# The four PSUM copies of the next group's turned inputs, moved from ScalarE to VectorE in the scan of a language-model tower

### What does this kernel compute?

```python
dt = jax.nn.softplus(jnp.einsum('blr,dr->bld', dt, W_dt) + b_dt)
A = -jnp.exp(A_log)
deltaA = jnp.exp(dt[..., None] * A)
deltaBu = dt[..., None] * Bm[:, :, None, :] * xconv[..., None]
def combine(c1, c2):
    a1, b1 = c1
    a2, b2 = c2
    return (a2 * a1, a2 * b1 + b2)
_, h = jax.lax.associative_scan(combine, (deltaA, deltaBu), axis=1)
y = jnp.einsum('bldn,bln->bld', h, Cm) + xconv * Dskip
y = y * jax.nn.silu(z)
out = jnp.einsum('bld,od->blo', y, W_out)
```

### What was edited?

The four copies of the next group's turned inputs are made by VectorE, at the same step numbers, behind the scan of the step; ScalarE keeps only the two of the first group, whose code is now `first_dtuT`. The waits are the same two.

```diff
@@ block.scalar
-            def dtuT_copy(g, j, source):
-                act.wait_ge(s["dtu_turned"], g * GT + j + 1)
-                if g > 0:
-                    act.wait_ge(s["wT_ready"], GT * (NS * g - 1) + j + 1)
-                nc.scalar.activation(dtuT[:, j, :], source, ACT.Copy).then_inc(s["dtuT_ready"], 1)
+            def first_dtuT(j):
+                act.wait_ge(s["dtu_turned"], j + 1)
+                nc.scalar.activation(dtuT[:, j, :], y_ps[j][:, :], ACT.Copy).then_inc(s["dtuT_ready"], 1)
...
-                    if g + 1 < NG and v in DTC_AT:
-                        dtuT_copy(g + 1, DTC_AT.index(v), o_ps[:, :])
@@ block.vector
+            def dtuT_copy(g, j):
+                dve.wait_ge(s["dtu_turned"], g * GT + j + 1)
+                dve.wait_ge(s["wT_ready"], GT * (NS * g - 1) + j + 1)
+                nc.vector.tensor_copy(dtuT[:, j, :], o_ps[:, :]).then_inc(s["dtuT_ready"], 1)
...
                     scan_of(g * STEP_TILES + v)
+                    if g + 1 < NG and v in DTC_AT:
+                        dtuT_copy(g + 1, DTC_AT.index(v))
```

More of the change, by code:

```diff
@@ L783, in logits_copy @@
                                      ACT.Copy).then_inc(s["logits_read"], 1)
-            dtuT_copy(0, 0, y_ps[0][:, :])
-            dtuT_copy(0, 1, y_ps[1][:, :])
+            first_dtuT(0)
+            first_dtuT(1)
             for w in range(W_LEAD // 2):
```

### What does the profiler show before the change?

One profiled execution on the slowest core, in us unless ns is written; L12 is line 12 of the kernel. 1 busy time (PEld: TensorE's weight loads), 2 busy tenths in 40 slices (PEclk: granted clock), 3 DMA queues, 4 the chain that ended last, 5 costly groups with the idle time before them and its releaser, 6 DMA issues.

```text
span 820.8 us, 14841 instructions
## 1 busy us (share of the span) xinstructions
PE 716.8 (87%) x4834; PEld 617.4 (75%) x4835; DVE 532.8 (65%) x881; ACT 549.8 (67%) x833; POOL 486.0 (59%) x308
## 2 busy tenths in 40 slices
PE   2799956898899989998899865799999999999994
PEld 1344425787789878987799754699999999999993
DVE  2776678998999899988999758433333333333331
ACT  1369898999999999999999610444444444444430
POOL 6828405999999999999999800123333333333322
PEclk9899986999999999999999995799999999999998
DMA  5300010111111243114512316066221222222221
GB/s 123 66 2 2 2 41 17 60 54 39 55 51 52 91 160 106 46 62 142 154 49 101 125 52 155 26 187 186 38 33 32 37 38 38 38 32 33 37 32 20
DMA packets 46301, 53.65 MB, mean 65 GB/s; under 512 B 15952, under 2 KB 33808, under 8 KB 46128
## 3 DMA queue, kind: packets, MB, share of 16 engines
q1 hardware_dynamic: 38000, 40.74, 16.4%
q0 software_dynamic: 8256, 12.33, 9.1%
HBM read 43.61 MB, written 9.44 MB: 65 GB/s over the span
## 4 chain that ended last, share of the span: by engine, by line
PE 62%; ACT 21%; DVE 8%; POOL 3%; issue 3%; DMA 2%; POOLq 0%; DVEq 0%; ACTq 0%
PE bank L1341 47%; ACT arena L756 9%; ACT arena L762 9%; PE bank L1435 7%; PE bank L1447 6%; PE bank L1611 1%; DMA h_res<-in_embedding,id_u 1%; DVE arena L963 1%; DVE arena L1067 1%; POOL h_res L453 1%; POOL rows_sb L533 1%; POOL arena L549 1%; PE bank L1456 1%; DMA out<-rows_sb,to_u 0%; PE bank L1359 0%
## 5 line engine op out<-in xcount | busy, mean ns | idle before, releaser
L1067 DVE TENSOR_TENSOR_SCAN arena<-arena,bank 128x512 f32<-128x512 f32 x170 | 199.0, 1206 | 9.6 <-POOL g_own L533 3.2
L1435 PE MATMUL bank<-ident,arena 128*128 128x128 f32 x1024 | 160.3, 281 | 30.0 <-ACT arena L756 21.6
L756 ACT ACTIVATE arena<-arena 128x512 f32<-128x512 f32 x256 | 181.4, 711 | 5.3 <-PE bank L1435 4.5
L762 ACT ACTIVATE arena<-arena 128x508 f32<-128x508 f32 x256 | 180.2, 706 | 2.9 <-DVE arena L1060 2.9
L581 POOL DMA_INDIRECT out<-rows_sb,to_u x39 | 61.9, 1587 | 174.3 <-DVE from_u L1256 81.8
L1435 PEld LDWEIGHTS bank<-ident,arena 128*128 128x128 f32 x1024 | 120.8, 144 | 53.3 <-issue 24.6
L1341 PEld LDWEIGHTS bank<-xT,arena 128*128 128x128 f32 x1248 | 147.6, 194 | 4.8 <-ACT hT L857 1.9
L1341 PE MATMUL bank<-xT,arena 128*128 128x128 f32 x1248 | 148.1, 278 | 2.2 <-ACT xT L844 2.2
L533 POOL TENSOR_TENSOR rows_sb<-hT,c_bc 128x1024 f32<-128x1024 f32 x43 | 102.3, 2378 | 38.0 <-DVE hT L1067 36.1
L1067 DVE TENSOR_TENSOR_SCAN hT<-arena,bank 128x512 f32<-128x512 f32 x86 | 101.3, 1205 | 7.0 <-POOL rows_sb L533 2.3
L533 POOL TENSOR_TENSOR g_own<-arena,c_bc 128x1024 f32<-128x1024 f32 x43 | 102.3, 2379 | 5.3 <-DVE arena L1067 3.7
(11 more groups left out here) (213 smaller groups left out, 1011.9 us busy)
## 6 DMA issues: line engine op xcount, KB each, us to landing
c_bc<-c_rows SPq DMA_DIRECT2D x64, 256.0 KB, 3.2
arena<-in_w SPq DMA_DIRECT2D x16, 1024.0 KB, 6.7
expert_in<-hact SPq DMA_DIRECT2D x4, 512.0 KB, 4.6
out<-h_res SPq DMA_DIRECT2D x4, 512.0 KB, 5.3
arena<-in_w_in SPq DMA_DIRECT2D x1, 1024.0 KB, 5.2
h_res<-in_b SPq DMA_DIRECT2D x1, 1024.0 KB, 9.3
rows_sb<-expert_in,from_u POOLq DMA_INDIRECT x39, 2.8
out<-rows_sb,to_u POOLq DMA_INDIRECT x39, 3.8
```

The source lines that it names most:

```text
L756: nc.scalar.activation(wT[:, q % WSL, j, :], dtuT[:, j, :], ACT.Copy, scale=bT[:, j, q:q + 1]).then_inc(s["wT_ready"], 1)
L762: nc.scalar.activation(seqs(decay[u % ASL])[:, :, 1:L], seqs(dt_sb[:, g, d, :])[:, :, 1:L], ACT.Exp, scale=a_sb[:, d, n:n + 1]).then_inc(s ...
L1067: nc.vector.tensor_tensor_scan(h_buf[u % HSL], decay[u % ASL], dbt_ps[u % DSL][:, :], 0.0, ALU.mult, ALU.add).then_inc(s["scan_ready"], 1)
L1435: ins = nc.tensor.transpose(dbt_ps[u % DSL][:, bass.ts(j, P)], wT[:, q % WSL, j, bass.ts(d, P)], ident[:, :])
```

### How long did it take before?

| | before |
|---|---|
| median of three runs | 822.38 us (821.78 to 823.06) |
| the profiled execution, its time | 822.55 us |
| its span in the trace | 820.8 us |
| busy, TensorE matmuls | 716.8 us (87%) |
| busy, ScalarE | 549.8 us (67%) |
| busy, VectorE | 532.8 us (65%) |
| busy, GpSimd | 486.0 us (59%) |

### Faster or slower?

Run time went up by 1.0%.

The changed kernel takes 830.19 us (median of four runs, 828.81 to 832.12) against 822.08 us before (the three runs of the table above and a fourth): the ratio of the runs is 1.0105, with a 95% interval of 1.0093 to 1.0117, and that of the two medians 1.0099. It is slower by 8.1 us. The forecast was 829 us.

A forecast was written before the change was run, and what follows sets the result against it. ScalarE was taken as closest to the limit, but copies waiting in VectorE's order as setting the loss: 2.8 us for each later passage and about 2 for the first, given as 7 in sum, 829.4 us; predicted 829, range 822 to 833.

The forecast's parts named there:

- The first copy's input is held back by GpSimd's fourth product: Third passage: transposition begins only at 371.31, after GpSimd's product; VectorE stands from 368.9 to 372.0, step 54 2.5 us late.
- The second and third copy wait about 0.4 us each: At a passage, one scan after the scan that lets TensorE transpose: estimated waits of about 0.4 us each.
- Step 61 is 3.1 us late: Third passage: after earlier idle time swallows part of the delay, step 61 begins near 383.5 against 380.4.
- 0.3 us a period are made up: VectorE's idle time before arena scans and statistics recovers only 0.3 us a period; ScalarE's gain becomes idle time.
- The rival: Between passages ScalarE sets the pace, absorbing the delay: three times 2.3 us come off, 815.5 us; chance of faster 0.15.

### Why was the prediction right, and which of its terms were off?

The main cause of the 8.1 us is that the copies stand in VectorE's order before their inputs are ready. The twelve moved copies wait 12.6 us in sum for their transpositions, and every scan behind them waits too. In a period these waits, 4.2 us, use up the 3.3 us of idle time that VectorE had in the same steps (1.2 and 1.2 for GpSimd's products, 0.8 for TensorE), and the work of the copies, 2.0 us of added busy time, no longer finds any: together with 0.9 us of more idle time that is the 2.93 us by which the period grew.

Two runs show it from both sides. With four operations of 0.67 us a passage on VectorE that wait for nothing, the kernel took 822.30 us, unchanged; with the same twelve copies one step later in VectorE's order it took 823.04. So neither the work nor the engine that does it costs the 8 us, but the place in the order. A third run had only waits on VectorE and the copies left on ScalarE; it took 830.77 us, as much as the changed kernel's 830.19. It shows that waiting costs time without any copy, but not how much of the 8 us is waiting: 1.75 of its 6.0 us of waits a passage are its own, and 2 to 2.5 us of its loss lie outside the scan.

The direction, the place and the mechanism held; the wait of the later copies was sized too small, ScalarE's share too large, and the sum was added up too low. Steps are the scan's 64 in a group, and a passage is where one group follows another; 52 to 61 are those around it. Point by point:

- *The first copy's input is held back by GpSimd's fourth product, and VectorE stands for 3.1 us.* Measured: 3.08 us in the third passage, 2.97 and 3.07 in the other two, and the copy starts 0.7 us after the transposition, which GpSimd's product had held. The scan behind could have run: with that copy one step later, it did, 1.23 us after the scan before it. In the changed kernel it began behind the copy, at 377.51, though the scans before it were over at 373.8. The Trainium skill, in "PSUM — Partial Sum Buffer", section "Engine vs sequencer instructions", says that the queues of ScalarE, VectorE and GpSimd are strict FIFO; the trace agrees.
- *The second and third copy wait about 0.4 us each.* This term was too small: 0.57 us. The copies took 0.69 us instead of 0.666 where they had waited. Their weight is large beside the first: with the first copy alone moved one step, the period shrank by 0.7 us of the 2.9; with all four moved, by 2.4. A turn of scan, transposition, second scan and copy takes 3.50 us where two scans take 2.3, and there are two such turns a passage.
- *Step 61 is 3.1 us late.* It begins 17.0 us after step 52 (388.5, reckoned from the four scans that start at 387.35, against 371.49); before it was 13.83 (380.41 against 366.58). That is 3.1 us late.
- *0.3 us a period are made up, the rest stays, since ScalarE's gain becomes idle time.* The period grew by 2.93 us against 2.8 forecast, and ScalarE's idle time in it went from 1.6 to 6.3 us. The first passage cost 1.9 us against about 2, counted from the start of the scan. In sum the scan phase is 7.7 us longer and the measured time 8.1. The forecast put 7 us as the sum, but twice 2.8 and 2 are 7.6; by its own terms it should have said 830.0 us from the 822.38 that it started from. The right sum lies nearer to the 830.19 us measured.
- *The rival: ScalarE sets the pace, and three times 2.3 us come off.* The 2.3 us, four copies of 0.58 us, were already too much, since they are durations and the next operation starts earlier:

```profile
372.38 0.57 ACT L747 ACTIVATE arena<-bank 128x512 f32<-128x512 f32 x1
372.86 0.71 ACT L756 ACTIVATE arena<-arena 128x512 f32<-128x512 f32 x1
```

A copy takes 0.48 us from ScalarE here, and its busy time fell by 1.83 us a period. Even that was not to be had: with the copies left out altogether the kernel fell by 2.2 us, not 6.9. What holds back the rest was read from the trace and not tested: before the change VectorE is busy 79.9 us of 86.1, and of the other 6.2 it waits 2.4 for GpSimd's products and 3.3 for TensorE's results; without the copies only 0.8 of these are gone. The Trainium skill, in "Perfetto Trace Analysis", section "Identifying the Most-Contended Engine", takes the engine of highest occupancy as the one to relieve first. By the busy times that is ScalarE with 84.5 us, and without its copies the period was 0.8 us shorter.

What was not tried is a placement at which the move pays: with the copies one step later the kernel is still 1.0 us behind the one before, and 3.2 behind the one without copies.

### What carries over to other kernels?

Before moving an operation to an engine with idle time, ask when its input is ready in that engine's own order: idle time is there for it only if its input has come by then, and a wait for that input uses it up. Four operations as long as the copies, which waited for nothing, were free; the copies with their waits cost 2.9 us a period, and the same copies one step later in the order 0.5. Where a scan of VectorE sets off the transposition that a copy of VectorE then needs, the order closes a loop through two engines: with one scan between the two, as in the change, each such copy waited 0.57 us; with two, in the third passage, none did. And the worth of relieving the fullest engine is measured at once by leaving the work out: here 2.2 us, not the 6.9 taken off.

### What did the runs show of the hardware?

- ScalarE's scaled copies show 0.71 us each and start 0.61 us apart, its copies out of PSUM show 0.58 us with the next operation 0.48 us behind their start, and VectorE's copies show 0.67 to 0.69 us, with the next scan 0.58 to 0.61 us behind their start. Durations added up overstate a busy engine; the distance of starts is what an operation takes from it.
- VectorE's statistics over 128x512 fp32 out of SBUF took 0.67 us, as long as its copy of 128x512 out of PSUM (0.665 us where its input was long ready).
- A copy that had waited for its input showed 0.69 us, one that had not 0.66 to 0.67.
- The kernel with waits alone was 2 to 2.5 us longer outside the scan phase too, in code that the edit does not touch. In its profiled execution the part ahead of the scan phase took 128.4 us against 127.7 before the change, and the part behind it 353.6 against 352.2; in the other kernels these parts took 127.3 to 128.2 and 351.5 to 353.0. Nothing in these runs explains it.
